# Transfers of 6144 and 4058 columns, a first tile in five pieces and an overlapping last chunk, in an autoencoder's forward pass

## The chip, the core and the metric

The kernel runs on one core of one Trainium2 chip. The metric is the device time of one execution in microseconds (us), the median over runs. TensorE, VectorE (DVE), ScalarE (ACT), GpSimd (POOL) and SyncE (SP) run their own instruction streams and meet only in semaphores; 16 DMA engines serve the queues of SyncE and ScalarE.

## What is computed

All values are 32-bit floats; x is 1024 x 10202, w is 10202 x 32, b has 32 values, y is 1024 x 10202.

```python
h = jax.nn.sigmoid(x @ w + b)
y_pred = jax.nn.sigmoid(h @ w.T)
```

So 41.8 MB are read and as many written, around two products with an inner or outer size of only 32.

## The kernel before

*Tiling.* x and y go in 8 tiles of 128 rows. A tile's columns are split in 5 chunks of 2048 (the last has 2010, padded with zeros by a memset), a chunk in 4 rounds of 4 blocks of 128 columns. A chunk's columns are laid out so that partition p of w_sb holds neighbouring rows of w; a block takes every 16th or 32nd column.

*Stages of a tile.* TensorE transposes the four blocks of a round into a PSUM bank (`turn`, line 330). DVE copies the bank to `turned` (line 266); in tile 0 ScalarE takes every second round (line 200). TensorE multiplies the turned blocks with w into four quarters of `sum_ps` (`add`, line 337). After the last round DVE copies the quarters, TensorE adds them (`add_quarters`, line 345), and ScalarE makes h with the bias (`hidden`, line 223). `decode` (line 356) multiplies h with w_cols, the transposed w, into four banks of logits for one chunk, and ScalarE applies the sigmoid in two halves (`probs`, line 210).

*Order.* The streams are written out by hand. In the step of chunk c of tile t TensorE does the turn of c, then the add of the chunk before, then a decode: chunks 0 to 2 of tile t - 1 in steps 2 to 4, chunks 3 and 4 in steps 0 and 1 of the tile after (`chunk_step`, LATE = 2). Tiles 2 to 7 run in a loop of two tiles. A turn waits for the copies that free its bank, a decode for the sigmoids of the chunk before it.

*Loads.* SyncE issues all x loads in pieces of 4096, 4096 and 2010 columns (`load`, line 136), into one of two x buffers by the tile's parity. Tiles 0 and 1 are issued at the start, with w after the first piece (line 149) and the end of w in three transfers after tile 0's x (line 153). A piece of tile t + 2 is issued when tile t's chunks of the same piece are turned. TensorE waits for a piece ahead of its first chunk.

*Stores.* ScalarE issues y in the same pieces (`store`, line 192): a piece goes out behind the first half sigmoid of the chunk that follows it. Before a y buffer's piece is written again, ScalarE waits for its store of two tiles before (`stored`).

*Constants.* GpSimd clears the padding of w and x, builds ident and same_d, and then releases TensorE, which runs 20 warm-up transposes (line 379), and ScalarE. The bias comes in four transfers of 32 single elements (line 236).

Of the kernel before, what the change touches and what calls it, by code (L numbers as in the profile page):

```python
# [5 lines left out]
def rec_autoencoder(nc: bass.Bass, x: bass.AP, w: bass.AP, b: bass.AP, y: bass.AP):  # L6

# [14 lines left out]
    P = 128  # L22
# [14 lines left out]
    WARM = 20  # L37
# [7 lines left out]
    def part_cols(c):  # L45

        return slice((c - c % 2) * CHUNK, min(V, (c - c % 2 + 2) * CHUNK))

    def part_chunks(c):
        return 1 if c == CHUNKS - 1 else 2  # L50

    ctx = ExitStack()
    with ctx:
# [9 lines left out]
        x_sb = sb("x_sb", [P, 2 * CHUNKS, CHUNK])  # L63
        y_sb = sb("y_sb", [P, 2 * CHUNKS, CHUNK])
# [5 lines left out]
        bias = sb("bias", [P, 1])  # L70
# [10 lines left out]
        w_padded = sem("w_padded")  # L81
        w_loaded = sem("w_loaded")
        w_end_loaded = sem("w_end_loaded")
        w_cols_ready = sem("w_cols_ready")
        bias_loaded = sem("bias_loaded")
        consts_ready = sem("consts_ready")
        pool_step = sem("pool_step")

        x_loaded = [sem(f"x_loaded{i}") for i in range(2 * CHUNKS)]
# [9 lines left out]
        stored = [sem(f"stored{i}") for i in range(2 * CHUNKS)]  # L99

        def part_of(buf, parity, c):

            first = parity * CHUNKS + c - c % 2
            return buf[:, first:first + part_chunks(c), :].rearrange("p a b -> p (a b)")

        last = (CHUNKS - 1) * CHUNK
        rows_each = CHUNK_BLOCKS
        whole = (V - last) // rows_each
        spread = whole // 16 * 16
        left = V - last - whole * rows_each  # L110
        w_loads = [(w_sb[:, 0:CHUNKS - 1, :, :].rearrange("p (a c) m d -> p a (c m d)", c=2),
                    w[0:last, :].rearrange("(a p m) d -> p a (m d)", p=P, m=2 * rows_each))]
        w_end_loads = [
            (w_sb[0:spread, CHUNKS - 1, :, :].rearrange("p m d -> p (m d)"),
             w[last:last + spread * rows_each, :].rearrange("(p m) d -> p (m d)", m=rows_each)),
            (w_sb[spread:whole, CHUNKS - 1, :, :].rearrange("p m d -> p (m d)"),
# [16 lines left out]
        def _(sp):  # L133
# [299 lines left out]
```

## Time and profile before

| | |
|---|---|
| median of 3 runs | 212.09 us (211.91 to 212.23) |
| the profiled execution | 212.17 us |
| its span | 210.4 us |
| TensorE (PE) busy | 179.4 us, 85% of the span |
| VectorE (DVE) busy | 100.7 us, 48% |
| ScalarE (ACT) busy | 87.3 us, 41% |
| mean granted TensorE clock | 0.948 |
| DMA | 7544 packets, 85.06 MB, mean 404 GB/s |
| x loads of 2048 KB | 16, median 23.0 us from issue to landing |
| y stores of 2048 KB | 16, median 18.2 us from issue to landing |

The span is the profiled part of the execution. A busy share is a mean over stages with different limits. In the trace views, "PE", "DVE", "ACT" and "SPq" or "ACTq" (a queue's issues) name engines, "L330" a line of the kernel, PEclk the granted TensorE clock as a share of full speed, and the DMA share the mean busy share of the 16 DMA engines (packets count in the window in which they start, so a short window can show more than 1).

### The profile page before, as it was taken

How to read it: one execution, taken by the hardware profiler on the slowest of the kernel's cores; microseconds unless marked ns; L12 is line 12 of the kernel's file. 1: busy time of each engine (PE TensorE's matmuls, PEld its weight loads, DVE VectorE, ACT ScalarE, POOL GpSimd, SP SyncE). 2: the span in 40 equal slices, each digit the busy share in tenths (PEclk: the TensorE clock that was granted, in tenths of full speed). 3: DMA queues.
4: the chain of work that ended last, by engine and by line, in shares of the span. 5: the costliest groups of instructions: out<-in, count | busy, mean ns of one | idle time of the engine just before them, and what ended most of it. 6: DMA issues, size and time to landing. Idle time of an engine off the chain costs nothing.

```text
span 210.4 us, 5520 instructions
## 1 busy us (share of the span) xinstructions
PE 179.4 (85%) x2276; PEld 130.0 (62%) x2276; DVE 100.7 (48%) x161; ACT 87.3 (41%) x100; POOL 2.9 (1%) x14
## 2 busy tenths in 40 slices
PE   1876999999999999999999999999999999764000
PEld 1766888776777667776777677767776766310000
DVE  0072666865466545665566546664567545000000
ACT  2041320333734363535353435443554345699000
POOL 5000000000000000000000000000000000000000
PEclk9996999999999999999999999999999999799555
DMA  7799999999999999999999999999999999999980
GB/s 224 287 442 388 427 413 430 425 431 422 427 416 437 418 432 424 429 421 435 431 422 434 428 429 430 418 440 429 434 426 429 425 430 411 392 413 434 425 342 22
DMA packets 7544, 85.06 MB, mean 404 GB/s; under 512 B 1006, under 2 KB 1007, under 8 KB 3436
## 3 DMA queue, kind: packets, MB, share of 16 engines
q1 hardware_dynamic: 3884, 43.09, 49.3%
q10 hardware_dynamic: 3648, 41.79, 47.0%
q8 instruction: 9, 0.15, 0.3%
q14 instruction: 3, 0.02, 0.0%
HBM read 43.09 MB, written 41.79 MB: 403 GB/s over the span
## 4 chain that ended last, share of the span: by engine, by line
PE 78%; DMA 7%; ACT 5%; issue 2%; SPq 0%; ACTq 0%
PE work_ps L330 40%; PE work_ps L337 18%; PE logit_ps L356 17%; DMA x_sb<-in_r_x_dram 7%; ACT y_sb L210 5%; PE work_ps L356 1%; PE work_ps L345 1%; ACT h_sb L223 0%; SPq L149 0%; ACTq L192 0%; SPq L136 0%; ACTq L247 0%; ACTq L205 0%; ACTq L222 0%
## 5 line engine op out<-in xcount | busy, mean ns | idle before, releaser
L266 DVE COPY turned<-work_ps 128x512 f32<-128x512 f32 x150 | 93.9, 684 | 75.2 <-PE work_ps L330 75.1
L210 ACT ACTIVATE y_sb<-logit_ps 128x1024 f32<-128x1024 f32 x74 | 72.0, 1027 | 75.8 <-PE logit_ps L356 75.8
L330 PEld LDWEIGHTS work_ps<-ident,x_sb 128*128 128x128 f32 x640 | 78.9, 195 | 30.3 <-issue 21.9
L330 PE MATMUL work_ps<-ident,x_sb 128*128 128x128 f32 x640 | 90.5, 291 | 3.9 <-DMA x_sb<-in_r_x_dram 3.9
L356 PE MATMUL logit_ps<-w_cols,h_sb 32*128 32x512 f32 x296 | 43.0, 651 | 2.4 <-ACT y_sb L210 2.4
L337 PE MATMUL work_ps<-turned,w_sb 128*32 128x128 f32 x1280 | 43.4, 276 | 0.5 <-ACT h_sb L223 0.5
L337 PEld LDWEIGHTS work_ps<-turned,w_sb 128*32 128x32 f32 x1280 | 32.6, 110 | 10.1 <-ACT h_sb L223 5.3
L356 PEld LDWEIGHTS logit_ps<-w_cols,h_sb 32*128 32x128 f32 x296 | 11.8, 186 | 11.8 <-issue 6.7
L200 ACT COPY turned<-work_ps 128x512 f32<-128x512 f32 x10 | 5.9, 587 | 17.5 <-PE work_ps L330 17.5
L379 PE MATMUL work_ps<-ident 128*128 128x128 f32 x20 | 3.9, 380 | 4.4 <-POOL same_d L179 4.4
L223 ACT ACTIVATE h_sb<-work_ps,bias 128x128 f32<-128x128 f32 x8 | 2.9, 367 | 10.5 <-PE work_ps L345 10.5
L379 PEld LDWEIGHTS work_ps<-ident 128*128 128x128 f32 x20 | 3.6, 206 | 4.4 <-POOL same_d L179 4.4
L210 ACT ACTIVATE y_sb<-work_ps 128x1024 f32<-128x1024 f32 x6 | 5.9, 1064 | 0.4 <-PE work_ps L356 0.4
L356 PE MATMUL work_ps<-w_cols,h_sb 32*128 32x512 f32 x24 | 4.3, 789 | 1.6 <-ACT y_sb L210 1.0
L276 DVE STREAM_TRANSPOSE w_cols<-w_sb 128x1024 f32<-128x1024 f32 (+1 forms) x3 | 4.9, 1641 | 0.0
L272 DVE COPY quarters<-work_ps 128x128 f32<-128x128 f32 x8 | 2.3, 292 | 2.8 <-PE work_ps L337 2.1
L356 PEld LDWEIGHTS work_ps<-w_cols,h_sb 32*128 32x128 f32 x24 | 1.1, 204 | 4.0 <-ACT y_sb L210 3.3
L345 PE MATMUL work_ps<-quarters,same_d 128*128 128x128 f32 x16 | 3.2, 281 | 0.0
L345 PEld LDWEIGHTS work_ps<-quarters,same_d 128*128 128x128 f32 x16 | 2.4, 192 | 0.8 <-issue 0.8
L238 ACT ACT_TABLE_LOAD x1 | 1.3, 1283 | 3.2 <-issue 3.2
L179 POOL TENSOR_SCALAR_AFFINE_SELECT same_d<-same_d 128x128 f32<-128x128 f32 x4 | 1.2, 308 | 0.6
L170 POOL MEMSET w_sb<- 128x512 f32 x1 | 0.5, 524 | 0.3 <-POOLq L422 0.3
(9 smaller groups left out, 1.6 us busy)
## 6 DMA issues: line engine op xcount, KB each, us to landing
x_sb<-in_r_x_dram SPq DMA_DIRECT2D x16, 2048.0 KB, 23.0
out_dram<-y_sb ACTq DMA_DIRECT2D x16, 2048.0 KB, 18.2
x_sb<-in_r_x_dram SPq DMA_DIRECT2D x8, 1005.0 KB, 25.8
out_dram<-y_sb ACTq DMA_DIRECT2D x8, 1005.0 KB, 18.3
w_sb<-in_L_rec_w_dram SPq DMA_DIRECT2D x1, 1024.0 KB, 11.2
w_sb<-in_L_rec_w_dram SPq DMA_DIRECT2D x1, 224.0 KB
bias<-in_L_rec_b_dram ACTq DMA_DIRECT2D x4, 0.1 KB, 7.8
w_sb<-in_L_rec_w_dram SPq DMA_DIRECT2D x1, 26.0 KB
```

Of the source, the lines that this page charges most:

```text
L200: nc.scalar.copy(turned[:, r % TURNED, :], turn_ps[r % TURN_BANKS][:, :]).then_inc(round_copied_act, 1)
L210: nc.scalar.activation(cols[:, e * per:(e + 1) * per, :], logits[:, e * per * BANK:(e + 1) * per * BANK].rearrange("p (g v) -> p g v", v=B ...
L223: nc.scalar.activation(h_sb[:, parity, :], sum_ps[:, P:2 * P], ACT.Sigmoid, bias=bias[:, 0:1]).then_inc(h_ready, 1)
L238: nc.scalar.activation(warm[0:1, 0:1], ident[0:1, 0:1], ACT.Sigmoid)
L266: nc.vector.tensor_copy(turned[:, slot, :], bank[:, :]).then_inc(round_copied, 1)
L272: nc.vector.tensor_copy(quarters[:, :], sum_ps[:, 0:P]).then_inc(quarters_copied, 1)
L276: nc.vector.transpose(w_cols[:, first:stop, :].rearrange("k c v -> k (c v)").rearrange("k (i m) -> k m i", i=D), w_sb[:, first:stop, :, :] ...
L330: ins = nc.tensor.transpose(bank[:, j * P:(j + 1) * P], blocks[:, m, :], ident[:, :])
L337: ins = nc.tensor.matmul(sum_ps[j * D:(j + 1) * D, 0:P], w_sb[:, c, r % CHUNK_ROUNDS * ROUND + j, :], turned[:, (parity * ROUNDS + r) % TU ...
L345: nc.tensor.matmul(sum_ps[:, P:2 * P], same_d[:, :], quarters[:, :], start=True, stop=True).then_inc(sum_ready, 1)
L356: ins = nc.tensor.matmul(logits[:, g * BANK:(g + 1) * BANK], h_sb[at, parity, :], w_cols[at, c, :], start=True, stop=True)
L379: nc.tensor.transpose(turn_ps[0][:, 0:P], ident[:, :], ident[:, :])
```

## The change

- x and y move in two pieces per tile, chunks 0 to 2 (6144 columns) and 3 to 4 (4058); tile 0's x in five pieces, one per chunk, each with its own semaphore.
- The last chunk starts 38 columns early, at 8154, and is full: 38 columns are computed twice. Its rows of w that chunk 3 has already are cleared in w_sb by DVE once w_cols is made. The memsets of the padding leave. In the last chunk ScalarE does the second half of the sigmoids first, and waits for chunk 3's before the first half.
- w comes in rows of 2 KB per chunk and partition (before 4 KB, for two chunks), its end in one transfer. The transposes of w go chunk by chunk; that of the last chunk moves from tile 1 to the end of tile 0.
- The bias comes as four rows of 32 values in one transfer and is transposed by DVE.
- TensorE's warm-up waits for ident alone and has 16 transposes; same_d is waited for ahead of tile 1.

```diff
-    WARM = 20
+    WARM = 16
+    MOVES = [0, 3]
...
-    def part_cols(c):
-
-        return slice((c - c % 2) * CHUNK, min(V, (c - c % 2 + 2) * CHUNK))
-
-    def part_chunks(c):
-        return 1 if c == CHUNKS - 1 else 2
+    def chunk_cols(c):
+
+        start = min(c * CHUNK, V - CHUNK)
+        return slice(start, start + CHUNK)
+
+    def move_cols(k):
+
+        return slice(MOVES[k] * CHUNK, V if k + 1 == len(MOVES) else MOVES[k + 1] * CHUNK)
+
+    def move_stop(k):
+
+        return CHUNKS if k + 1 == len(MOVES) else MOVES[k + 1]
 
...
-        x_sb = sb("x_sb", [P, 2 * CHUNKS, CHUNK])
-        y_sb = sb("y_sb", [P, 2 * CHUNKS, CHUNK])
+        x_sb = sb("x_sb", [P, 2, CHUNKS * CHUNK])
+        y_sb = sb("y_sb", [P, 2, CHUNKS * CHUNK])
...
-        bias = sb("bias", [P, 1])
+        bias_rows = sb("bias_rows", [P, D])
+        bias = sb("bias", [P, D])
...
+        w_rows = w[0:(CHUNKS - 1) * CHUNK, :].rearrange("(c p m) d -> p c (m d)", c=CHUNKS - 1, p=P)
+        w_end_rows = w[chunk_cols(CHUNKS - 1), :].rearrange("(p m) d -> p (m d)", p=P)
+
+        again, again_rows = divmod((CHUNKS - 1) * CHUNK - chunk_cols(CHUNKS - 1).start, CHUNK_BLOCKS)
 
...
-            def load(t, parity, c):
-                cols = part_cols(c)
-                sp.dma_start(part_of(x_sb, parity, c)[:, 0:cols.stop - cols.start],
-                             x_tiles[t, :, cols]).then_inc(x_loaded[parity * CHUNKS + c], 16)
+            def load(t, parity, k):
+                cols = move_cols(k)
+                sp.dma_start(x_sb[:, parity, cols], x_tiles[t, :, cols]).then_inc(x_loaded[parity * len(MOVES) + k], 16)
+
+            def load_first(c):
+                cols = slice(c * CHUNK, min(V, (c + 1) * CHUNK))
+                sp.dma_start(x_sb[:, 0, cols], x_tiles[0, :, cols]).then_inc(x_first[c], 16)
 
             def tile_step(t, parity):
-                for c in range(0, CHUNKS, 2):
-                    sp.wait_ge(round_turned, ROUNDS * t + (c + part_chunks(c)) * CHUNK_ROUNDS)
-                    load(t + 2, parity, c)
-
-            for t in range(2):
-                for c in range(0, CHUNKS, 2):
-                    load(t, t, c)
-                    if (t, c) == (0, 0):
-                        for to, rows in w_loads:
-                            sp.dma_start(to, rows).then_inc(w_loaded, 16)
-                if t == 0:
-                    sp.wait_ge(w_padded, 1)
-                    for to, rows in w_end_loads:
-                        sp.dma_start(to, rows).then_inc(w_end_loaded, 16)
+                for k in range(len(MOVES)):
+                    sp.wait_ge(round_turned, ROUNDS * t + move_stop(k) * CHUNK_ROUNDS)
+                    load(t + 2, parity, k)
+
+            load_first(0)
+            load_first(1)
+            sp.dma_start(w_sb[:, 0:CHUNKS - 1, :, :].rearrange("p c m d -> p c (m d)"), w_rows).then_inc(w_loaded, 16)
+            load_first(2)
+            sp.dma_start(w_sb[:, CHUNKS - 1, :, :].rearrange("p m d -> p (m d)"), w_end_rows
+                         ).then_inc(w_end_loaded, 16)
+            load_first(3)
+            load_first(4)
+            for k in range(len(MOVES)):
+                load(1, 1, k)
...
-            nc.gpsimd.memset(w_sb[:, CHUNKS - 1, :, :], 0.0).then_inc(w_padded, 1)
-            for parity in range(2):
-                step(nc.gpsimd.memset(x_sb[:, parity * CHUNKS + CHUNKS - 1, V - last:], 0.0))
             step(nc.gpsimd.memset(ident[:, :], 0.0))
-            step(nc.gpsimd.affine_select(out=ident[:, :], in_=ident[:, :], compare_op=ALU.not_equal, fill=1.0,
-                                         base=0, pattern=[[-1, P]], channel_multiplier=1))
+            nc.gpsimd.affine_select(out=ident[:, :], in_=ident[:, :], compare_op=ALU.not_equal, fill=1.0,
+                                    base=0, pattern=[[-1, P]], channel_multiplier=1).then_inc(ident_ready, 1)
+            nc.gpsimd.memset(bias_rows[:, :], 0.0).then_inc(bias_zeroed, 1)
...
-                if c % 2 or c == CHUNKS - 1:
-                    cols = part_cols(c)
-                    act.wait_ge(probs_ready, EVACS * (CHUNKS * t + c + 1))
-                    act.dma_start(y_tiles[t, :, cols], part_of(y_sb, parity, c)[:, 0:cols.stop - cols.start]
-                                  ).then_inc(stored[parity * CHUNKS + c - c % 2], 16)
+                for k in range(len(MOVES)):
+                    if c + 1 == move_stop(k):
+                        act.wait_ge(probs_ready, EVACS * (CHUNKS * t + c + 1))
+                        act.dma_start(y_tiles[t, :, move_cols(k)], y_sb[:, parity, move_cols(k)]
+                                      ).then_inc(stored[parity * len(MOVES) + k], 16)
 
...
-                if uses is not None and c % 2 == 0:
-                    act.wait_ge(stored[parity * CHUNKS + c], 16 * uses)
+                if uses is not None and c in MOVES:
+                    act.wait_ge(stored[parity * len(MOVES) + MOVES.index(c)], 16 * uses)
                 act.wait_ge(logits_ready, CHUNKS * t + c + 1)
-
-                cols = part_of(y_sb, parity, c).rearrange("p (g a v) -> p a g v", g=G, v=BANK)[:, c % 2, :, :]
+                cols = y_sb[:, parity, chunk_cols(c)].rearrange("p (g v) -> p g v", v=BANK)
                 per = G // EVACS
-                for e in range(EVACS):
+
+                for n, e in enumerate((1, 0) if c == CHUNKS - 1 else (0, 1)):
+                    if n and c == CHUNKS - 1:
+                        act.wait_ge(probs_ready, EVACS * (CHUNKS * t + c))
                     nc.scalar.activation(cols[:, e * per:(e + 1) * per, :],
                                          logits[:, e * per * BANK:(e + 1) * per * BANK].rearrange(
                                              "p (g v) -> p g v", v=BANK),
                                          ACT.Sigmoid).then_inc(probs_ready, 1)
-                    if e == 0 and (uses is not None or c or parity):
+                    if n == 0 and (uses is not None or c or parity):
 
...
-            for g in range(G):
-                act.dma_start(bias[g * D:(g + 1) * D, 0:1], b.rearrange("(d o) -> d o", o=1)).then_inc(bias_loaded, 16)
-            act.wait_ge(consts_ready, 1)
+
+            act.wait_ge(bias_zeroed, 1)
+            act.dma_start(bias_rows[0:P:D, :], bass.AP(tensor=b.tensor, offset=b.offset, ap=[[0, G], [1, D]])
+                          ).then_inc(bias_loaded, 16)
+            act.wait_ge(ident_ready, 1)
...
-                nc.vector.transpose(w_cols[:, first:stop, :].rearrange("k c v -> k (c v)").rearrange(
-                                        "k (i m) -> k m i", i=D),
-                                    w_sb[:, first:stop, :, :].rearrange("p c m d -> p (c m) d")
-                                    ).then_inc(w_cols_ready, stop - first)
+                for c in range(first, stop):
+                    nc.vector.transpose(w_cols[:, c, :].rearrange("k (i m) -> k m i", i=D), w_sb[:, c, :, :]
+                                        ).then_inc(w_cols_ready, 1)
 
...
-                    dve.wait_ge(w_loaded, 16 * len(w_loads))
+                    dve.wait_ge(w_loaded, 16)
                     w_columns(0, 2)
+                if r == 3 * CHUNK_ROUNDS - 2:
+                    dve.wait_ge(bias_loaded, 16)
+                    nc.vector.transpose(bias[:, :], bias_rows[:, :]).then_inc(bias_ready, 1)
                 if r == 4 * CHUNK_ROUNDS - 2:
                     w_columns(2, 4)
+            dve.wait_ge(w_end_loaded, 16)
+            w_columns(4, 5)
+            dve.wait_ge(w_cols_ready, CHUNKS)
+            nc.vector.memset(w_sb[0:again, CHUNKS - 1, again_rows:, :], 0.0).then_inc(w_end_trimmed, 1)
+            nc.vector.memset(w_sb[0:again + 1, CHUNKS - 1, 0:again_rows, :], 0.0).then_inc(w_end_trimmed, 1)
...
-                if r == 3 * CHUNK_ROUNDS - 1:
-                    dve.wait_ge(w_end_loaded, 16 * len(w_end_loads))
-                    w_columns(4, 5)
...
-                if c % 2 == 0:
-                    pe.wait_ge(x_loaded[parity * CHUNKS + c], 16 * use)
-                blocks = part_of(x_sb, parity, c).rearrange("r (p m) -> r m p", p=P)
+                if early(t):
+                    pe.wait_ge(x_first[c], 16)
+                elif c in MOVES:
+                    pe.wait_ge(x_loaded[parity * len(MOVES) + MOVES.index(c)], 16 * use)
+                blocks = x_sb[:, parity, chunk_cols(c)].rearrange("r (p m) -> r m p", p=P)
...
-            pe.wait_ge(consts_ready, 1)
+            pe.wait_ge(ident_ready, 1)
 
...
-            pe.wait_ge(w_end_loaded, 16 * len(w_end_loads))
+            pe.wait_ge(w_end_trimmed, 2)
+            pe.wait_ge(consts_ready, 1)
```

## Rows read from the trace of the kernel before

**Rows 1.** The page, part 2: busy tenths of the DMA engines in 40 slices

```profile
DMA  7799999999999999999999999999999999999980
```

**Rows 2.** DMA queues: packets, MB, share of 16 engines (q1 loads, q10 stores)

```profile
q1 hardware_dynamic: 3884, 43.09, 49.3%
...
q10 hardware_dynamic: 3648, 41.79, 47.0%
...
q8 instruction: 9, 0.15, 0.3%
```

**Rows 3.** A window in the loop: us, each engine's busy us, PEclk, DMA share, GB/s

```profile
53.00:75.00 22.00, 22.00 (x289) 16.07 (x288) 12.90 (x22) 10.56 (x12) 0.00 (x0) 1.00 1.01 427
```

**Rows 4.** TensorE in order of time: start us, us, line, operation, count

```profile
17.36 3.45 PE L330 MATMUL work_ps<-ident,x_sb 128*128 128x128 f32 x16 [2.86 <-DMA x_sb<-in_r_x_dram]
...
21.93 2.21 PE L330 MATMUL work_ps<-ident,x_sb 128*128 128x128 f32 x16
...
28.38 2.21 PE L330 MATMUL work_ps<-ident,x_sb 128*128 128x128 f32 x16
...
31.53 2.21 PE L330 MATMUL work_ps<-ident,x_sb 128*128 128x128 f32 x16
...
155.72 2.29 PE L330 MATMUL work_ps<-ident,x_sb 128*128 128x128 f32 x16
```

**Rows 5.** ScalarE and the stores it issues, in order of time

```profile
169.12 0.34 ACTq L192 DMA_DIRECT2D out_dram<-y_sb  x1
...
177.57 0.34 ACTq L192 DMA_DIRECT2D out_dram<-y_sb  x1
...
181.21 1.93 ACT L210 ACTIVATE y_sb<-logit_ps 128x1024 f32<-128x1024 f32 x2
...
194.71 0.34 ACTq L192 DMA_DIRECT2D out_dram<-y_sb  x1
```

**Rows 6.** Issues at 169.12, 194.71, 0.75, near 2.2, 4.43: KB, us to landing

```profile
out_dram<-y_sb ACTq DMA_DIRECT2D x1, 1005.0 KB, 15.9
...
out_dram<-y_sb ACTq DMA_DIRECT2D x1, 1005.0 KB, 15.2
...
x_sb<-in_r_x_dram SPq DMA_DIRECT2D x1, 2048.0 KB, 8.5
...
x_sb<-in_r_x_dram SPq DMA_DIRECT2D x1, 1005.0 KB, 18.0
...
x_sb<-in_r_x_dram SPq DMA_DIRECT2D x1, 2048.0 KB, 22.7
```

**Rows 7.** Windows of the drain

```profile
182.00:184.00 2.00, 2.00 (x12) 0.55 (x8) 0.00 (x0) 1.57 (x3) 0.00 (x0) 0.50 0.85 360
...
190.00:200.00 10.00, 1.52 (x12) 0.31 (x8) 0.00 (x0) 4.68 (x6) 0.00 (x0) 0.76 1.03 434
...
206.00:208.00 2.00, 0.00 (x0) 0.00 (x0) 0.00 (x0) 0.00 (x0) 0.00 (x0) 0.50 0.06 24
```

**Rows 8.** DMA packets of 7.9:9.9, 9.9:11.3 and 18.5:20.5 us

```profile
DMA packets 191, 0.37 MB, mean 185 GB/s; under 512 B 107, under 2 KB 107, under 8 KB 189
...
DMA packets 151, 0.59 MB, mean 421 GB/s; under 512 B 7, under 2 KB 7, under 8 KB 151
...
DMA packets 208, 0.70 MB, mean 349 GB/s; under 512 B 46, under 2 KB 47, under 8 KB 190
```

**Rows 9.** SyncE's issues at the start, in order of time

```profile
0.75 0.40 SPq L136 DMA_DIRECT2D x_sb<-in_r_x_dram  x1
...
1.68 1.21 SPq L136 DMA_DIRECT2D x_sb<-in_r_x_dram  x2
...
4.43 1.50 SPq L136 DMA_DIRECT2D x_sb<-in_r_x_dram  x3
```

**Rows 10.** Windows at the start

```profile
0.75:1.75 1.00, 0.00 (x0) 0.00 (x0) 0.00 (x0) 0.00 (x0) 0.89 (x4) 1.00 0.00 0
...
18.00:20.00 2.00, 2.00 (x12) 2.00 (x11) 0.69 (x2) 0.59 (x1) 0.00 (x0) 0.50 1.21 404
```

More of the change, by code:

```diff
@@ L79, in rec_autoencoder @@
         logit_ps = pb("logit_ps", [P, G * BANK])
-        w_padded = sem("w_padded")
         w_loaded = sem("w_loaded")
         w_end_loaded = sem("w_end_loaded")
+        w_end_trimmed = sem("w_end_trimmed")
         w_cols_ready = sem("w_cols_ready")
+        bias_zeroed = sem("bias_zeroed")
         bias_loaded = sem("bias_loaded")
+        bias_ready = sem("bias_ready")
+        ident_ready = sem("ident_ready")
         consts_ready = sem("consts_ready")
         pool_step = sem("pool_step")
-        x_loaded = [sem(f"x_loaded{i}") for i in range(2 * CHUNKS)]
+        x_first = [sem(f"x_first{i}") for i in range(CHUNKS)]
+        x_loaded = [sem(f"x_loaded{i}") for i in range(2 * len(MOVES))]
         round_turned = sem("round_turned")
@@ L98, in rec_autoencoder @@
         probs_ready = sem("probs_ready")
[L99 to L116, printed above, removed]
-             w[last + spread * rows_each:V - left, :].rearrange("(p m) d -> p (m d)", m=rows_each)),
-            (w_sb[whole:whole + 1, CHUNKS - 1, 0:left, :].rearrange("p m d -> p (m d)"),
-             w[V - left:V, :].rearrange("(p m) d -> p (m d)", m=left)),
-        ]
+        stored = [sem(f"stored{i}") for i in range(2 * len(MOVES))]
+        w_rows = w[0:(CHUNKS - 1) * CHUNK, :].rearrange("(c p m) d -> p c (m d)", c=CHUNKS - 1, p=P)
+        w_end_rows = w[chunk_cols(CHUNKS - 1), :].rearrange("(p m) d -> p (m d)", p=P)
+        again, again_rows = divmod((CHUNKS - 1) * CHUNK - chunk_cols(CHUNKS - 1).start, CHUNK_BLOCKS)
         def early(t):
@@ L156, in _ @@
                     tile_step(2 * i + e, e)
-            for parity in range(2):
-                for c in range(0, CHUNKS, 2):
-                    sp.wait_ge(stored[parity * CHUNKS + c], 16 * TILES // 2)
+            for each in stored:
+                sp.wait_ge(each, 16 * TILES // 2)
         @block.gpsimd
@@ L240, in _ @@
                 copy_round(r)
[L241 removed]
+            act.wait_ge(bias_ready, 1)
             hidden(0, 0)
@@ L380, in _ @@
             for c in range(CHUNKS):
-                turn(0, 0, 1, c, False)
+                turn(0, 0, None, c, False)
                 if c == 1:
-                    pe.wait_ge(w_loaded, 16 * len(w_loads))
+                    pe.wait_ge(w_loaded, 16)
                 if c >= 1:
                     add(0, 0, c - 1)
-            pe.wait_ge(w_end_loaded, 16 * len(w_end_loads))
+            pe.wait_ge(w_end_trimmed, 2)
+            pe.wait_ge(consts_ready, 1)
             for c in range(CHUNKS):
```

6 lines of the change are left out of this document (2 added, 4 removed).

## Prediction

> **What bounds the kernel now.** I read the page's shares first, then the DMA queues, then windows over the loop and the drain, then the order of time at the start and at the end. TensorE is busy for 85% of the span (the table), and the DMA line stands at 9 tenths in nearly every slice [rows 1], so either could set the end. The queues decide it: loads hold 49.3% and stores 47.0% of sixteen engines' span [rows 2], together 96.3%, so all idling of the DMA engines is under 4% (210.4 x 0.037 = 7.8 us), nearly all at the two ends. In the tile loop TensorE is busy for 22.00 of 22.00 us and DMA moves 427 GB/s at full share [rows 3]. Both are full, but a tile moves 2 x 5.22 MB, which at 0.427 MB/us is 24.5 us, while TensorE needs 127.3 / 6 = 21.2 (its turn of tile 1 starts at 28.38, that of tile 7 at 155.72 [rows 4]). So DMA is the slower of the two and piles up stores; they drain after the last one is issued at 194.71 [rows 5], and it lands 15.2 us later, at 209.9 [rows 6].
>
> The drain has a second reading. From 190 to 200 us the engines move 434 GB/s; at 206 to 208 it is 24 GB/s at a share of 0.06, which is 1/16 [rows 7]: a single DMA engine is left, about 5 us behind the rest. The instruction queue has 9 packets that hold 0.3% of sixteen engines' span, some 10 us of one engine's time [rows 2]; if they sit on one engine, they are that lag. The end is set by this late engine: its start, its own packets, and any time in which it has nothing to do.
>
> So an edit gains only if it removes work or idle time from that late engine, and loses if it lets the store queue run dry on it. TensorE's own time counts only through the moment at which it makes loads or stores possible.
>
> **Start and rate.** *Larger pieces.* A tile's row of 40,808 bytes is now three packets (16,384, 16,384, 8,040) and becomes two. 4 KB packets run at 421 GB/s (9.9 to 11.3 us [rows 8]), the loop's mix of mean 13,603 bytes at 427 [rows 3]: per engine (a sixteenth) that is 155.7 ns and 509.7 ns a packet. With time = a + b x bytes, b is 0.0372 ns a byte and a 3.3 ns. A DMA engine serves 8 of the 128 rows, so 15 tile moves (7 x, 8 y) save 15 x 8 x 3.3 = 0.40 us; tile 0's x goes from three to five pieces and gives back 16 x 3.3 = 0.05. There are 13 fewer transfers, each with a completion write of about 10 ns: 0.1. Sum -0.45 us. Bounds: 0 (if a packet has no fixed cost), and -2.4 us, if the merged loop ran at the 434 GB/s of the drain [rows 7]: 1.6% of some 150 us.
>
> *Bias.* Four transfers of single 4-byte elements leave; one of four rows of 128 bytes comes. From 7.9 to 9.9 us DMA moves only 185 GB/s, with 107 of 191 packets under 512 bytes [rows 8]: against 421 that is 2 x (1 - 185/421) = 1.1 us lost. This stretch is also the first of the w packets, so I give the bias 0.5 of it; bounds 0 and -1.1. The rule in the Trainium skill, DMA: Bandwidth & Descriptors, section Specifications, is that a transfer wants at least 512 bytes for line rate, and the 128-byte rows are still under it; by that rule alone the edit brings only the smaller count, and that the slow stretch is the one with the tiny packets agrees with it.
>
> *w.* The first 8192 rows go from 256 packets of 4 KB to 512 of 2 KB. By the packet term it costs 16 x 3.3 = 0.05 us. The only 2 KB packets in the trace are those of the end of w: at 18.5 to 20.5 us the rate is 349 GB/s [rows 8], so 0.25 MB of them cost 2 x (1 - 349/425) = 0.36 us; four times as many cost 1.4. Bounds 0 to +1.4. I take +0.5, nearer the small end as those belong to three transfers of uneven partitions that now become one. Bias and w cancel: 0, bounds -1.1 to +1.4.
>
> *Zero cost.* GpSimd loses three memsets before ident, and there are 4 warm-up transposes fewer; x's first chunk lands near 9.25 - 2.45 = 6.8 us (issued at 0.75 [rows 9], landed after 8.5 [rows 6], less 1 MB at 427 GB/s). The added half-order swap and wait of the last chunk, the extra DVE transposes (same columns in five instructions for three), the bias transpose and the two memsets that TensorE now waits for before tile 1 all lie in tile 0, where TensorE waits for x anyway: DVE's added 1 to 1.5 us end near 25 us, before tile 1's x. If that cover went, they would cost at most those 1.5 us of TensorE, priced like the delay below.
>
> **Where TensorE now waits.** Before, tile 1's first piece (4096 columns) is issued at 4.43 [rows 9] and lands 22.7 us later, at 27.1 [rows 6]; TensorE needs it at 28.38, so it is early. After, the first piece is 6144 columns: 1 MB more, 2.45 us, lands 29.6. Tile 0 itself is done earlier: its last x lands by 20.2 (the second issue after 1.68, so near 2.2 [rows 9], and 18.0 [rows 6]) and behind it stand a turn (2.2), and two adds of 1.1, so TensorE is through near 24.6 and idles 5 us. Tile 1 starts at 29.6, 1.2 late. Then the clock: after the wait up to 17.36 us, shorter than this one, the granted clock fell to 0.50 (1.2 GHz) [rows 10], and 16 transposes with 32 matmuls took 4.57 us (17.36 to 21.93) where the same group takes 3.15 (28.38 to 31.53) [rows 4]. That is 1.4 more. Lateness of TensorE at tile 1: 2.6 us, bounds 0 (w and bias faster, clock kept) and 4. In the loop it has no idle time to win this back [rows 3].
>
> **Where that meets DMA.** Tile 6's first store is issued after its second chunk now, at 177.57; after the change after its third, right behind the first sigmoid of the fourth, at 181.21 [rows 5]. With TensorE 2.6 late: 183.85. The first packet of a transfer moves 1.0 us after its issue (nothing moves from 0.75 to 1.75 us [rows 10]), so 184.85. Until then there is only tile 5: its last store is issued at 169.12 [rows 5] and lands at 185.0 (15.9 later [rows 6]) on the late engine; less about 0.7 from last packet to landing and the 0.4 saved by then, that engine is dry at 183.9. It idles 0.95 us, and 15 others about 5 us (already now the share falls to 0.85 at 182 to 184 [rows 7]), which is free up to the late engine's lag. Tile 7's first store follows near 193.5 and has 5.2 MB (12 us) before it, so nothing runs dry again.
>
> Earlier, the same delay of the first store (near 55.5, load queue filled to about 57) idles at most the punctual engines. A y buffer is written again two tiles later, 2 x 21.5 less about 14 us after its store's issue (three chunks of 4.3 and the half sigmoid), 29 us; the stores of the last tiles land after up to 15.9 [rows 6] and those of the full loop later, so this comes near, with 2.3 us of slack between a chunk's sigmoids (1.93, [rows 5]) and TensorE's next decode (4.3). Both are near, and in the range.
>
> **Sum**, against the profiled execution's 212.17 (span 210.4; median of the runs 212.09, the same within its spread): -0.45 -0.5 +0.5 +0.95 = +0.5, so 212.6.
>
> **Rivals.**
> *Gain survives* (28%): the clock isn't lowered, or the piece lands earlier. Then lateness is 1.2 or less, the first packet is there at 183.5, before 183.9, and only the -0.45 (with a share of the bias) is left: 211.0 to 211.7. For it: tile 0 has short waits and the clock may already be recovering; against: the fall after a shorter wait.
> *Start and rate improve too* (10%): the whole dip of 1.1 goes and the loop runs faster, 209.7 to 211.0. The Trainium skill, DMA: Bandwidth & Descriptors, section Anatomy of one DMA, gives each DMA a fixed cost of about 2.0 us; by it 13 fewer transfers would be worth up to 26 us if nothing covered it. The loop's full DMA share [rows 3] shows it covered, so it adds nothing to this chance beyond the last landing.
> *The 2 KB packets of w* (15%), slower from one mechanism: they sit ahead of all of tile 0's later x, on every engine, and push both the end and TensorE by the same time. It decides as soon as they cost over 0.9 us more than 4 KB ones; at 1.4 to 2: 213.5 to 214.7.
> *Buffers* (7%): a y buffer is not free or the load queue runs dry on the late engine too: 213 to 214.
> *Forecast* (40%): 211.9 to 213.4.
>
> **How the numbers follow.** About 0.2% (0.42 us) is what a measurement here tells from none. Faster: nearly all of the first two rivals less those near the edge, 0.33. Slower: half of the forecast's range, w and buffers, 0.38. Same: 0.29. Range 210.4 to 214.5, from the w case to the better start; the forecast alone has 211.9 to 213.4.
>
> **What would show it.** In the changed profile: TensorE idle before tile 1 until 29 to 30 us, with a clock of 0.50 behind it; the first w landing and the rate at its packets; a gap in DMA share between 178 and 185 us, with tile 6's first store issued at 183 to 184; one engine's tail after 205 us that has grown shorter as the others wait. The prediction is wrong if tile 1 starts by 28.4 at full clock, if the one-engine tail stays 5 us (no idling of the others), or if the rate in the loop is above 432 GB/s.

## The result, and the profile after

The changed kernel takes 210.73 us (median of 20 runs, 209.97 to 212.60) against 212.12 for the kernel before (20 runs, 211.67 to 212.24); its runs spread over 2.6 us for 0.6. The ratio is 0.9947, with a 95% interval of 0.9931 to 0.9964: 0.5% faster, where 0.2% slower was forecast. (The ratios of this document go by the means of the runs, here 210.94 against 212.04 us, so they can differ a little from what the medians give.) The profiled execution took 210.87 us, its span is 209.1.

The page of the changed kernel, parts 1 and 2 (busy time; then tenths in 40 slices of 5.2 us: the granted clock, the DMA engines' share, GB/s):

```profile
PE 177.8 (85%) x2272; PEld 129.5 (62%) x2272; DVE 101.8 (49%) x166; ACT 87.2 (42%) x100; POOL 2.1 (1%) x12
...
PEclk9999979999999999999999999999999999999755
...
DMA  6999999999999999999999999999999999299996
...
GB/s 232 393 425 452 426 444 420 417 440 390 435 404 310 425 427 431 429 421 434 429 450 407 428 425 425 452 417 431 424 437 421 429 439 408 96 451 396 448 405 298
```

Against [rows 1], the first slices now read 9 from the second on (393 GB/s in it), and there is one hole late in the span, a 2 with 96 GB/s. A third place shows only in the last row: the 13th slice (about 63 to 68 us) moves 310 GB/s while the DMA engines are busy for 9 tenths of it. All three have to be read: the start gained, and the loop and the drain each have a weak place that the kernel before did not have.

The DMA packets from the span's start to 10 and 45 us, first of the kernel before, then of the changed one:

```profile
DMA packets 420, 2.46 MB, mean 246 GB/s; under 512 B 204, under 2 KB 204, under 8 KB 292
...
DMA packets 1922, 17.20 MB, mean 382 GB/s; under 512 B 379, under 2 KB 380, under 8 KB 1136
```

```profile
DMA packets 757, 3.04 MB, mean 304 GB/s; under 512 B 40, under 2 KB 40, under 8 KB 501
...
DMA packets 2022, 18.09 MB, mean 402 GB/s; under 512 B 184, under 2 KB 184, under 8 KB 952
```

By 10 us 3.04 MB have moved for 2.46: 0.58 MB, 1.4 us at 425 GB/s. By 45 us the lead is 0.89 MB, 2.1 us. So the whole gain is there before tile 2, and a part of it is lost again. In the loop nothing is gained in these rows: from 60 to 178 us the kernel before moves 428 GB/s in 4234 packets, the changed one 423 in 2765, which is 0.62 MB less. Windows of 62 to 68 us, first of the kernel before, then of the changed one with its two queues (packets, MB, share of 16 engines), show where:

```profile
DMA packets 200, 2.61 MB, mean 434 GB/s; under 512 B 16, under 2 KB 16, under 8 KB 65
```

```profile
DMA packets 97, 1.89 MB, mean 315 GB/s; under 512 B 16, under 2 KB 16, under 8 KB 16
...
q1 hardware_dynamic: 61, 1.50, 80.2%
q10 hardware_dynamic: 35, 0.38, 14.7%
```

There 0.72 MB less move. From 56 to 62 us the changed kernel moves almost nothing but stores (2.51 of 2.52 MB), then almost nothing but loads; in the kernel before the two run side by side (0.98 MB of loads and 1.61 of stores from 62 to 68 us). Why the loads are slow there isn't shown.

TensorE in order of time, changed kernel (start us, us, operation), to be set beside [rows 4]:

```profile
5.61 2.21 PE L337 MATMUL work_ps<-ident,x_sb 128*128 128x128 f32 x16 [0.74 <-DMA x_sb<-in_r_x_dram]
...
28.14 3.63 PE L337 MATMUL work_ps<-ident,x_sb 128*128 128x128 f32 x16 [4.29 <-DMA x_sb<-in_r_x_dram]
...
32.71 2.21 PE L337 MATMUL work_ps<-ident,x_sb 128*128 128x128 f32 x16
```

Its first turn starts at 5.61 for 9.34. But tile 1's starts at 28.14 after 4.29 us of waiting for x, and the 16 transposes take 3.63 us; from it to the next turn there are 4.57 us, the same 4.57 that the slow group of [rows 4] took. The granted clock is 0.50 from 29 to 31 us, the lower of the two levels (1.2 GHz). The windows show it, and then the drain, to be set beside [rows 7] (us; busy us of PE, PEld, DVE, ACT, POOL; clock; DMA share; GB/s):

```profile
29.00:30.00 1.00, 1.00 (x6) 1.00 (x6) 0.69 (x1) 0.00 (x0) 0.00 (x0) 0.50 1.02 438
...
178.00:183.00 5.00, 3.40 (x54) 1.69 (x50) 0.29 (x1) 2.69 (x4) 0.00 (x0) 1.00 0.19 75
...
183.00:204.00 21.00, 6.60 (x48) 1.66 (x44) 0.00 (x0) 12.44 (x14) 0.00 (x0) 0.80 1.01 430
...
204.00:206.00 2.00, 0.00 (x0) 0.00 (x0) 0.00 (x0) 0.00 (x0) 0.00 (x0) 0.50 1.02 438
...
206.00:208.00 2.00, 0.00 (x0) 0.00 (x0) 0.00 (x0) 0.00 (x0) 0.00 (x0) 0.50 0.63 268
```

From 178 to 183 us DMA moves 75 GB/s: the store queue is dry. The tail of a single engine is gone, since at 204 to 206 us all engines still run (438 GB/s) and then all end together. The store that ends the gap, ScalarE in order of time:

```profile
170.41 0.34 ACTq L189 DMA_DIRECT2D out_dram<-y_sb  x1
...
182.34 0.35 ACTq L189 DMA_DIRECT2D out_dram<-y_sb  x1
```

The store before it is issued at 170.41, tile 6's first at 182.34; in [rows 5] it was at 177.57. This is the idle time that the prediction described for the drain; what it had wrong is the start, and the stretch at 62 to 68 us it did not expect to cost anything.

### The profile page after: what moved, and what is told of

The parts are those of the page before. It is cut to its first block, busy times and chain, and to the rows that moved or that the text cites. A ratio compares the mean times of both kernels' runs of the same rounds, so it can differ in the third digit from the quotient of the medians.

```text
span 209.1 us, 5478 instructions
## 1 busy us (share of the span) xinstructions
PE 177.8 (85%) x2272; PEld 129.5 (62%) x2272; DVE 101.8 (49%) x166; ACT 87.2 (42%) x100; POOL 2.1 (1%) x12
## 2 busy tenths in 40 slices
DMA packets 5732, 85.06 MB, mean 407 GB/s; under 512 B 600, under 2 KB 600, under 8 KB 1368
## 4 chain that ended last, share of the span: by engine, by line
PE 72%; DMA 11%; ACT 6%; SPq 2%; issue 1%; ACTq 0%
PE work_ps L337 37%; PE logit_ps L363 17%; PE work_ps L344 17%; DMA x_sb<-in_r_x_dram 11%; ACT y_sb L209 6%; SPq L137 1%; PE work_ps L352 1%; SPq L148 0%; SPq L146 0%; ACT h_sb L222 0%; ACTq L189 0%; ACTq L248 0%; ACTq L221 0%
## 5 line engine op out<-in xcount | busy, mean ns | idle before, releaser
L363 PE MATMUL logit_ps<-w_cols,h_sb 32*128 32x512 f32 x296 | 42.2, 639 | 3.1 <-ACT y_sb L209 3.1
L278 DVE STREAM_TRANSPOSE w_cols<-w_sb 128x512 f32<-128x512 f32 x5 | 4.9, 1037 | 0.7 <-DMA w_sb<-in_L_rec_w_dram 0.7
L363 PE MATMUL work_ps<-w_cols,h_sb 32*128 32x512 f32 x24 | 3.4, 638 | 1.8 <-ACT y_sb L209 1.3
L386 PE MATMUL work_ps<-ident 128*128 128x128 f32 x16 | 3.3, 397 | 1.5 <-POOL ident L170 1.5
L386 PEld LDWEIGHTS work_ps<-ident 128*128 128x128 f32 x16 | 3.1, 217 | 1.5 <-POOL ident L170 1.5
## 6 DMA issues: line engine op xcount, KB each, us to landing
w_sb<-in_L_rec_w_dram SPq DMA_DIRECT2D x1, 256.0 KB, 11.3
```

The lines of the kernel that those rows point to most:

```text
L278: nc.vector.transpose(w_cols[:, c, :].rearrange("k (i m) -> k m i", i=D), w_sb[:, c, :, :]).then_inc(w_cols_ready, 1)
L363: ins = nc.tensor.matmul(logits[:, g * BANK:(g + 1) * BANK], h_sb[at, parity, :], w_cols[at, c, :], start=True, stop=True)
L386: nc.tensor.transpose(turn_ps[0][:, 0:P], ident[:, :], ident[:, :])
```

## The experiments

Two theories on the start. A: the gain is the bias, whose single elements hold up the DMA engines there; all else in the change is worth nothing or less. B: it is the smaller first pieces of x and w. Two on the gap at the end. C: the piece of 6144 columns makes TensorE and tile 6's first store late, and that costs time; D: it is free, because the one late engine never stood still. One on the tail, E: the engine that ends last is late by its instruction fetches. The code shown is cut at "..."; all ratios are against the kernel before.

### The bias alone (e1)

```diff
...
-            for g in range(G):
-                act.dma_start(bias[g * D:(g + 1) * D, 0:1], b.rearrange("(d o) -> d o", o=1)).then_inc(bias_loaded, 16)
+            act.wait_ge(bias_zeroed, 1)
+            act.dma_start(bias_rows[0:P:D, :], bass.AP(tensor=b.tensor, offset=b.offset, ap=[[0, G], [1, D]])
+                          ).then_inc(bias_loaded, 16)
...
```

> The kernel before with one edit: the bias comes as four rows of 128 bytes and is transposed by VectorE. Theory A (the bias's single elements hold up the DMA engines at the start): about 1.4 us faster than before, since 2.46 MB had moved by 10 us in the profile before and 3.04 MB in that of the change, 0.58 MB or 1.4 us at 425 GB/s; DMA moves over 2.9 MB by 10 us, and the one-engine tail at the end keeps its 5 us. Theory B (the smaller first pieces of x and w bring it, not the bias): no change beyond 0.3 us, and 2.5 MB by 10 us. My prediction had 0.5 us for it.

Measured: 210.65 us, ratio 0.9931 (0.9918 to 0.9944). One edit gives as much as the whole change and, by the medians, a little more. DMA packets from 7.9 to 9.9 us, where [rows 8] had 185 GB/s with 107 packets under 512 bytes:

```profile
DMA packets 211, 0.88 MB, mean 438 GB/s; under 512 B 3, under 2 KB 3, under 8 KB 209
```

The dip is gone (438 GB/s). The tail of one engine stays: 12 GB/s from 206 to 210 us, and no gap before it. Theory A held for the bias, its number (1.4 us) too. That all the rest is worth nothing or less did not hold: e5, below, lies 1.2 us under this run.

### w in rows of 2 KB alone (e2)

```diff
...
-        w_loads = [(w_sb[:, 0:CHUNKS - 1, :, :].rearrange("p (a c) m d -> p a (c m d)", c=2),
-                    w[0:last, :].rearrange("(a p m) d -> p a (m d)", p=P, m=2 * rows_each))]
+        w_loads = [(w_sb[:, 0:CHUNKS - 1, :, :].rearrange("p c m d -> p c (m d)"),
+                    w[0:last, :].rearrange("(c p m) d -> p c (m d)", c=CHUNKS - 1, p=P))]
...
```

(with the layout of the columns that belongs to it, on all engines)

> The kernel before with w's first 8192 rows loaded as 512 packets of 2 KB for 256 of 4 KB (the columns of a chunk are laid out by chunk then, on all engines). Theory A: the packets cost what their fixed term costs, +0.05 us, so no change. Theory of the prediction's rival (2 KB packets run at a lower rate): 0.5 to 1.4 us slower. Theory B (smaller pieces fill the rings better): up to 1 us faster.

Measured: 212.28 us, ratio 1.0003 (0.9994 to 1.0012), so between 0.13 us less and 0.25 more. The prediction's 0.5 and the rival's 1.4 us are both out.

### The first x pieces alone (e3)

```diff
...
-                for c in range(0, CHUNKS, 2):
-                    load(t, t, c)
...
+            for c in range(CHUNKS):
+                cols = slice(c * CHUNK, min(V, (c + 1) * CHUNK))
+                sp.dma_start(x_sb[:, c, 0:cols.stop - cols.start], x_tiles[0, :, cols]).then_inc(x_first[c], 16)
...
```

> The kernel before with tile 0's x in five transfers (2048 columns, the last 2010), TensorE's waits left at the same columns, w behind the first two. Theory A: no change within 0.3 us in the end, as the bytes are the same and the bias's elements still run in between. Theory B (piece size at the start is what moved 0.58 MB more by 10 us): 1 us or more faster, with 2.9 MB or more by 10 us.

Measured: 211.73 us, ratio 0.9987 (0.9978 to 0.9995), with 2.53 MB by 10 us. A small gain of 0.1 to 0.5 us, not the 1 us of theory B.

### The change with the old bias (e4)

```diff
-            act.wait_ge(bias_zeroed, 1)
-            act.dma_start(bias_rows[0:P:D, :], bass.AP(tensor=b.tensor, offset=b.offset, ap=[[0, G], [1, D]])
-                          ).then_inc(bias_loaded, 16)
+            for g in range(G):
+                act.dma_start(bias[g * D:(g + 1) * D, 0:1], b.rearrange("(d o) -> d o", o=1)).then_inc(bias_loaded, 16)
...
```

> The changed kernel with the bias as before: four transfers of 32 elements of 4 bytes. Theory A: its gain goes, about 1.4 us slower than the changed kernel, 212 us or a little more, because tile 1 starts 1 to 1.5 us later too and the DMA engines stand still for longer between 178 and 184 us. Theory B: it stays at 210.7 to 211.

Measured: 212.30 us, ratio 1.0009 (0.9993 to 1.0025). The gain is gone. TensorE in order of time:

```profile
29.59 3.65 PE L333 MATMUL work_ps<-ident,x_sb 128*128 128x128 f32 x16 [4.27 <-DMA x_sb<-in_r_x_dram]
```

Tile 1 starts at 29.59, where the prediction, which had given the start no net gain, put it at 29.6. DMA moves 188 GB/s from 178 to 183 us and 394 from 206 to 210: the gap, as in the changed kernel, and a later end.

### Both pieces cut at 4096 (e5)

```diff
-    MOVES = [0, 3]
+    MOVES = [0, 2]
```

> The changed kernel with its two pieces per tile cut at 4096 columns (4096 and 6106) instead of 6144 and 4058. Theory C (the cut at 6144 delays tile 1's start and tile 6's first store, and so leaves the DMA engines idle between 178 and 183 us): tile 1 starts near 25.7 us, the first store of tile 6 goes out near 176 to 178, no window there falls under 380 GB/s, and the time is 0.3 to 1.2 us under the changed kernel's 210.7, with a one-engine tail back at the end. Rival D (the engine that was late had no idle time, so the idling of the others was free): 210.5 to 210.9, as the changed kernel.

Measured: 209.45 us, ratio 0.9870 (0.9856 to 0.9884): 1.3 us under the changed kernel, and faster than both kernels. Windows at the end, and TensorE at tile 1:

```profile
178.00:183.00 5.00, 3.76 (x26) 1.23 (x26) 0.00 (x0) 3.47 (x5) 0.00 (x0) 1.00 0.82 346
...
183.00:186.00 3.00, 1.71 (x18) 0.62 (x16) 0.00 (x0) 3.00 (x4) 0.00 (x0) 1.00 0.67 282
...
204.00:206.00 2.00, 0.00 (x0) 0.00 (x0) 0.00 (x0) 0.00 (x0) 0.00 (x0) 0.50 0.09 37
```

```profile
25.39 3.00 PE L337 MATMUL work_ps<-ident,x_sb 128*128 128x128 f32 x16 [1.86 <-DMA x_sb<-in_r_x_dram]
```

Tile 1 starts at 25.39. The gap is not gone but smaller: 346 GB/s at 178 to 183 us, 282 at 183 to 186, and the one-engine tail is back (37 GB/s, share 0.09). The stretch in the loop is gone: from 62 to 68 us it moves 433 GB/s, where the changed kernel has 315. Its clock fell as well (0.50 from 27 to 29 us), though the wait was 1.86 us only. Theory C held in the time, and in tile 6's first store (176.15); that no window falls under 380 GB/s did not, and how much of the 1.3 us belongs to the drain this run alone does not tell.

Set beside e1, this run says one thing more. It is the kernel before with the bias in rows and with the other parts of the change, and it is 1.2 us faster than the bias alone (209.45 for 210.65).

### The clock kept in the wait before tile 1 (e6)

```diff
...
             pe.wait_ge(consts_ready, 1)
+            wait_copied(0, ROUNDS - TURN_BANKS + 1)
+            wait_copied(0, ROUNDS - TURN_BANKS)
+            for _ in range(18):
+                nc.tensor.transpose(turn_ps[(ROUNDS - 2) % TURN_BANKS][:, 0:P], ident[:, :], ident[:, :])
...
```

> The changed kernel with 18 more transposes of ident (about 0.21 us each, 3.8 us) on TensorE in the idle time before tile 1. Theory C: the clock stays at 1.00 through tile 1's first turn, which takes 2.2 us for 3.6, all later stores go out 1.4 us earlier, and the time falls by 0.3 to 1.2 us. Rival D: the turn is 1.4 us shorter all the same and the time stays within 0.2 us of 210.7.

Measured: 209.72 us, ratio 0.9874 (0.9860 to 0.9889), 1.0 us under the changed kernel.

```profile
25.52 2.18 PE L398 MATMUL work_ps<-ident 128*128 128x128 f32 x18 [0.71 <-DVE w_sb L301]
...
27.76 2.21 PE L337 MATMUL work_ps<-ident,x_sb 128*128 128x128 f32 x16
```

The added transposes run from 25.52 to 27.70, tile 1's turn takes 2.21 us for 3.63, the granted clock is 1.00 in every microsecond from 24 to 32, and tile 6's first store is issued at 180.76 for 182.34. So TensorE's lateness costs time: 1.6 us of it are worth 1.0 us. In which place it costs isn't shown, and the drain is the less likely one. Its gap is as deep here (175 GB/s from 178 to 183 us, after 364 from 170 to 178 where the changed kernel has 421), but from 62 to 68 us this run moves 0.48 MB more than the changed kernel, 1.1 us at 425 GB/s:

```profile
DMA packets 119, 2.37 MB, mean 395 GB/s; under 512 B 9, under 2 KB 9, under 8 KB 9
```

The changed kernel, e4, e8 and e11 have this slow stretch (315, 343, 318 and 332 GB/s from 62 to 68 us); e5 and e6, the faster ones, have 433 and 395. So D, that the late TensorE costs nothing, is out; that the drain's gap alone is free is not ruled out.

### More instruction fetches (e7)

```diff
...
-            with pe.Fori(0, (TILES - 2) // 2) as i:
+            for i in range((TILES - 2) // 2):
...
```

> The kernel before with TensorE's loop of two tiles written out three times, the same work in more code. Theory E (the one engine that ends 5 us late is late by the instruction fetches): more than 9 packets on the instruction queue, the tail of one engine longer by 0.6 us for each, time up by 2 us or so for 3 to 4 more. Rival (the late engine is slow by itself): same tail, same time.

Measured: 212.01 us, ratio 0.9991 (0.9983 to 1.0000). The instruction queue's packets, and windows of the drain:

```profile
q8 instruction: 18, 0.29, 0.5%
```

```profile
204.00:206.00 2.00, 0.00 (x0) 0.00 (x0) 0.00 (x0) 0.00 (x0) 0.00 (x0) 0.50 0.50 206
...
206.00:208.00 2.00, 0.00 (x0) 0.00 (x0) 0.00 (x0) 0.00 (x0) 0.00 (x0) 0.50 0.16 64
...
208.00:210.00 2.00, 0.00 (x0) 0.00 (x0) 0.00 (x0) 0.00 (x0) 0.00 (x0) 0.50 0.04 16
```

Twice the fetches of [rows 2], and the time is the same. More engines are late (206 GB/s at 204 to 206 us, where the kernel before has 69), but the last one ends where it did. Theory E fell: that one engine is late is a fact of the trace, that the fetches make it late isn't shown, and its cause stays open.

### The long pieces sent as two transfers (e8)

```diff
...
-                sp.dma_start(x_sb[:, parity, cols], x_tiles[t, :, cols]).then_inc(x_loaded[parity * len(MOVES) + k], 16)
+                for cols in ([slice(0, 2 * CHUNK), slice(2 * CHUNK, 3 * CHUNK)] if k == 0 else [cols]):
+                    sp.dma_start(x_sb[:, parity, cols], x_tiles[t, :, cols]
+                                 ).then_inc(x_loaded[parity * len(MOVES) + k], 16)
...
```

(and the same for y)

> The changed kernel with each piece of 6144 columns sent as 4096 and 2048 in two transfers issued back to back. Only packet and transfer counts differ. Packet term of the prediction: 15 x 8 x 3.3 ns = 0.4 us slower and another 0.1 for the completion writes. If packets have no fixed cost that counts: the same as the changed kernel. Over 1 us slower would mean that large packets themselves raise the rate.

Measured: 213.04 us, ratio 1.0046 (1.0028 to 1.0065): 2.3 us slower than the changed kernel, against 0.5 at most. ScalarE's issues in order of time, this kernel and then the changed one:

```profile
162.86 1.61 ACTq L193 DMA_DIRECT2D out_dram<-y_sb  x2
...
184.17 0.35 ACTq L193 DMA_DIRECT2D out_dram<-y_sb  x1
```

```profile
161.66 0.34 ACTq L189 DMA_DIRECT2D out_dram<-y_sb  x1
```

Two stores issued in a row hold ScalarE's queue for 1.61 us here where one takes 0.34, and the sigmoids stand behind them (the pair at 184.17 took 0.84). Tile 6's store goes out at 184.17 for 182.34, and the gap grows: 120 GB/s from 178 to 183 us, 186 from 183 to 186, where the changed kernel has 75 and 426. That the issues make this run slow is my reading of these rows; as it changes issues and packets together, it says nothing on the packet term.

### The elements: how many, when, beside what (e9, e10, e13, e14, e15)

```diff
 # e9: each transfer of elements twice, the second into a spare buffer
+                for to in (bias, bias_b):
+                    act.dma_start(to[g * D:(g + 1) * D, 0:1], b.rearrange("(d o) -> d o", o=1)
+                                  ).then_inc(bias_loaded, 16)
...
 # e10: all four behind ScalarE's fifth round copy; e13: one first, three there
+                if r == 2 * CHUNK_ROUNDS + 1:
+                    for g in range(G):
+                        act.dma_start(bias[g * D:(g + 1) * D, 0:1], b.rearrange("(d o) -> d o", o=1)
+                                      ).then_inc(bias_loaded, 16)
...
 # e14 and e15: w behind the second x piece (e15 with the late bias of e10)
-                    if (t, c) == (0, 0):
+                    if (t, c) == (0, 2):
```

> The kernel before with the bias's four transfers of 32 single elements issued twice, the second time into a buffer that nobody reads. If each transfer of elements costs the start its share of 1.47 us (what the bias alone gave), 1.4 to 1.5 us slower than before, and under 2 MB moved by 10 us. If only their overlap with w's first packets costs, less than 0.5 us.

Measured: 212.15 us, ratio 1.0000 (0.9991 to 1.0009).

> The kernel before with the same four transfers of single elements, issued by ScalarE behind its fifth round copy (near 14 us) instead of first. If the elements cost the DMA engines the same work wherever they run: as before, 212.1. If they cost only where they meet the first packets of x and w: 0.7 us or more faster, with 3.2 MB moved by 10 us as in the first experiment, and no dip later.

Measured: 210.71 us, ratio 0.9945 (0.9929 to 0.9962).

> The kernel before with one of the bias's four transfers of elements issued first, as before, and three behind ScalarE's fifth round copy. Doubling them cost nothing and moving all four late gained 1.4 us. If any early transfer of elements sets off the whole loss: 212.1. If the loss comes with those that still run when w's first packets come (7.9 to 9.9 us): as the late version, 210.7, since one transfer is done before 7 us.

Measured: 210.92 us, ratio 0.9941 (0.9924 to 0.9958).

> The kernel before with w's transfer issued behind tile 0's second x piece instead of its first. The bias's elements then run beside x packets of 16 KB alone. If the loss needs small w packets beside them: over 3.0 MB by 10 us, no window of 2 us under 350 GB/s before 12 us, and about 210.7 to 211.2 (w lands later, so TensorE's first add is late, but tile 1's start is behind x either way). If elements alone cost it: 2.5 MB by 10 us and 212 or more.

Measured: 211.99 us, ratio 0.9993 (0.9984 to 1.0003).

> The run before this one with the bias's transfers late too, as its control: 3.2 MB by 10 us. The difference between the two in time is what the elements cost beside x alone: 1.4 us if they cost it by themselves, under 0.4 us if they need w's first packets.

Measured: 211.08 us, ratio 0.9946 (0.9928 to 0.9964).

Windows from 6 to 8 and 8 to 10 us, with the elements first and w behind x (e14), then with the elements late (e15):

```profile
6.00:8.00 2.00, 2.00 (x14) 1.90 (x12) 0.00 (x0) 0.00 (x0) 0.00 (x0) 1.00 0.75 287
...
8.00:10.00 2.00, 1.01 (x9) 0.88 (x8) 0.12 (x1) 0.00 (x0) 0.00 (x0) 1.00 1.00 361
```

```profile
6.00:8.00 2.00, 2.00 (x11) 2.00 (x10) 0.00 (x0) 0.00 (x0) 0.00 (x0) 1.00 0.98 418
...
8.00:10.00 2.00, 2.00 (x13) 2.00 (x12) 0.16 (x1) 0.00 (x0) 0.00 (x0) 1.00 1.05 451
```

Beside x packets alone the elements bring 418 GB/s down to 287 and 451 to 361, and e14 is 0.9 us slower than e15. So they don't need w's small packets, though beside these the rate falls lower (197 GB/s from 8 to 10 us in the kernel before). Issued near 17 us, in the middle of tile 1's loads, the same four cost nothing in the time, though by 45 us 17.71 MB have moved where e1 has 17.94. One first costs 0.2 us against four late, within the noise; four cost 1.4; eight cost no more than four (2.52 MB by 10 us for 2.46). That dose does not follow the number of elements. Why four transfers lose 1.4 us early and none late stays open: shown is only that the loss needs the first 10 us and more than one of them.

### The store's cut alone (e11)

```diff
...
+    STORES = [0, 2]
...
```

(x still moves in 6144 and 4058 columns, y in 4096 and 6106)

> The changed kernel with x still in 6144 and 4058 columns but y stored in 4096 and 6106. Tile 1 starts as late as in the changed kernel (near 28 us, clock at 0.50). If the store's cut alone makes the idle time of the DMA engines near 180 us: under 210 us, close to the 209.5 of the run with both cuts moved. If the load's cut makes it, by tile 1's start: 210.4 or more.

Measured: 212.60 us, ratio 1.0033 (1.0012 to 1.0054).

```profile
51.00:54.00 3.00, 3.00 (x48) 1.90 (x47) 2.46 (x5) 0.90 (x1) 0.00 (x0) 1.00 0.97 303
...
178.00:183.00 5.00, 3.64 (x50) 1.66 (x50) 0.30 (x2) 2.21 (x4) 0.00 (x0) 1.00 0.94 392
...
183.00:186.00 3.00, 2.08 (x16) 0.68 (x16) 0.00 (x0) 3.00 (x5) 0.00 (x0) 1.00 0.76 322
...
186.00:189.00 3.00, 1.71 (x16) 0.62 (x16) 0.00 (x0) 3.00 (x4) 0.00 (x0) 1.00 0.65 272
```

The gap at 178 to 183 us is filled (392 GB/s), but the rate is low in others: 322 and 272 GB/s from 183 to 189, where the small first piece is gone before the long second one is issued (186.78), and 303 GB/s at 51 to 54 with the engines busy (share 0.97), as in the stretch from 62 to 68 us (332 GB/s). The earlier store alone moves the loss and makes it larger. What e5 has besides it is the load's cut, and it is 3.1 us faster. Its tile 1 starts at 25.39, here it starts at 28.10; that the cut works through this start agrees with e6, but no run moves the start and nothing else.

### Cut at 4096 and the clock kept (e12)

```diff
...
-    MOVES = [0, 3]
+    MOVES = [0, 2]
...
+            for _ in range(7):
+                nc.tensor.transpose(turn_ps[(ROUNDS - 2) % TURN_BANKS][:, 0:P], ident[:, :], ident[:, :])
```

> The changed kernel with both pieces cut at 4096 columns and 7 more transposes of ident ahead of tile 1, so that the clock does not fall in the 1.9 us of idle time there. TensorE is 1.4 us earlier from tile 1 on. If TensorE's schedule still leaves the DMA engines idle: 0.3 to 0.9 us under the 209.45 without them. If the last engine's own work is the bound now: the same within 0.2 us.

Measured: 209.10 us, ratio 0.9883 (0.9855 to 0.9912), not to be told from e5's 0.9870 (0.9856 to 0.9884). Its tail is again that of a few engines at 204 to 206 us (61 GB/s), and tile 6's first store goes out at 174.80 for 176.15. So 1.35 us of TensorE are worth nothing clear of noise here, which fits a last engine that is bound by its own work. e5 is the better kernel to keep: one list changed, no added work.

## Why the prediction was wrong

*What bounds the kernel: right.* DMA sets the end, TensorE acts only through what it releases. e6 shows the second half: the clock kept by added transposes, no load or store changed, 1.0 us gained.

*The step that failed: the bias's term.* The sum was -0.45 (packets) -0.5 (bias) +0.5 (w) +0.95 (the late engine's idle time), and the bias is the term that turned its sign. I gave it 0.5 us of a dip of 1.1 us that I read in one window [rows 8]; it measured 1.47 (e1), more than the bound I had set. The window showed two of the microseconds in which the elements run; the loss had begun by 6 us, where 311 GB/s move from 6 to 8 us. Summed from the start, the kernel before has moved 2.46 MB by 10 us. Taking 3.3 MB for an undisturbed start (e10, e15: 3.25 and 3.28) the loss is 0.8 MB, 1.9 us, of which the time shows 1.5.

*w in 2 KB rows: mis-sized.* I took +0.5 with a bound of +1.4, from the slow packets at w's end [rows 8]; measured is 0.06, at most 0.25 (e2). The packet term alone (+0.05) was right, and the 349 GB/s of that stretch can't be laid to the packet's size. The two terms that I had let cancel made -1.4 together.

*Fewer packets: open.* I took -0.45, 0.2% of the time. The loop of e5, with 2774 packets from 60 to 178 us, moves 427 GB/s; the kernel before, with 4234, moves 428. Rates to 1 GB/s can't tell a saving of this size, and the end is set by one engine, not by their mean. The times say more: e5 lies 1.20 us under e1. The first pieces of x are worth 0.1 to 0.5 of it (e3), w's rows nothing, and some 0.7 to 1.1 us are left for the fewer packets and transfers and the smaller parts of the change. The pages agree: loads and stores hold 96.6% of 208.9 us in e1 (7360 packets) and 96.6% of 207.8 in e5 (5732 packets), 201.8 and 200.7 us of each engine. So the term was too small if anything, but no run changes the packets alone.

*The sum by the runs.* From 212.12: the bias -1.47 (e1), the rest of the change with the cut at 4096 -1.20 (e5 beside e1), the cut at 6144 instead +1.28 (the change beside e5), gives 210.73. It closes by construction; what it shows is that beside the bias a gain and a loss of over a microsecond each nearly cancel.

*Tile 1's start and the clock: right.* Forecast 29.6 us without a gain at the start; e4 has 29.59, the change 28.14, earlier by the 1.4 that the bias gave. The clock fell, and the group took 4.57 us as forecast. TensorE's lateness was to be 2.6 us and is 1.28 (tile 7's turn starts at 157.00 for 155.72). With the old bias it is 3.45 (159.17 in e4, where the slow group took 5.29 us), so the bias accounts for the missing 1.3 and more.

*Where that meets DMA: right in the drain, wrong in the loop.* Tile 6's first store: forecast 183.85, measured 182.34. The gap, the end of the one-engine tail and the idling of the punctual engines are there. I had one engine standing still for 0.95 us; the cut at 6144 costs 1.28 in all. But the delay of the first stores, near 55 us, was to cost nothing, as it would idle "at most the punctual engines". Behind it, from 62 to 68 us, the rate is 315 GB/s for 434, and e6, which is faster, gains there and not in the drain's gap. With the old bias (e4) 212.30 is measured; the sum without its bias term gives 213.1, so 0.8 too much, of which w's +0.5 that did not come is a part. That the recorded 212.6 lies near 212.30 is errors that cancel.

*The Trainium skill.* DMA: Bandwidth & Descriptors, section Specifications, wants at least 512 bytes in a transfer for line rate. By that rule the 128-byte rows of the new bias are too small as well. They cost nothing that shows: from 6 to 8 us, where they move, e1 has 379 GB/s, as much as e10, which has no bias packets there. The section Anatomy of one DMA gives its fixed cost of about 2.0 us for the path of transfers that GpSimd issues; the prediction set it beside transfers of SyncE and ScalarE, and no run here prices it for either.

*The rivals.* The measured time lies in the second (10%, 209.7 to 211.0: the whole dip goes and the rate rises). Its first half came true and more than that; a faster loop isn't in the windows, and what the cut at 6144 costs took its part back. So the case was named and priced, with too small a chance.

## What to carry to other kernels

In a kernel bound by DMA, sum the bytes moved from the start of the span and compare with the loop's rate, instead of reading one bad window: most of the early loss was paid at the end here (1.5 us of 1.9), and a few transfers of single elements were its cause; issue such loads as rows, or behind the first large ones. When transfers are made larger, look for the first wait on a whole piece and for the last queue that must stay filled: the same saving in packets with the cut at another column was worth 1.3 us more here. When one part of a change gives all of its time, test the rest without that part too: here it hid a gain of 1.2 us and a loss of 1.3.

## What the hardware showed that was not expected

- Four transfers of 32 elements of 4 bytes cost 1.4 us when issued first, eight cost the same, and four issued near 17 us nothing.
- The granted clock fell after a wait of TensorE of 1.86 us (e5, a turn of 3.00 us for 2.21) and of 4.29 us (the change); with 2.2 us of transposes in the wait it stayed at 1.00 (e6), and with 1.0 us of them in the shorter wait too (e12).
- Loads that ran almost alone from 62 to 68 us moved 315 GB/s in all in the changed kernel, loads and stores side by side 434 in the kernel before. Why isn't shown: loads alone before 50 us reach 442 (46 to 48 us).
- Two stores issued in a row held ScalarE's queue for 1.61 us in one place and 0.84 in another, one for 0.34 (e8).
- One DMA engine ends some 4 us behind the others in the kernels without a gap in the drain; twice the instruction fetches did not move its end (e7).
